# Rounding the low probability rows one slot later, a new order of GpSimd's program, and the gate product on VectorE, in a DiT block on one core

### What does this kernel compute?

```python
# x: (2, 1024, 512); W_K, W_Q, W_V: (16, 128, 512); W_O: (512, 2048)
h = _layernorm(x) * (1 + ca) + sa
k = einsum('ihd,bpd->biph', W_K, h)     # q, v alike
scores = einsum('biph,biqh->biqp', k, q)
masked = scores * mask - 1e10 * (1 - mask)          # causal
attn = softmax(masked / sqrt(128))
z = einsum('biqp,biph->biqh', attn, v)
x = x + ga * einsum('df,bqf->bqd', W_O, z_flat)     # ga: one row of 512 for each of 2 batches
h = _layernorm(x) * (1 + cb) + sb
x = x + gb * ffn(h)      # router, 6 routed and 2 shared experts
```

### Which lines change?

- ScalarE: the rounding of the low rows of unit U leaves the end of slot U and goes into slot U + 1, after the exponential of tile 4 and ahead of the rounding of z.
- GpSimd: its slot now begins with the low rows of the unit before, then splits the output weights, the value weights and the high rows, and ends with the q and k weights, of unit U + 2 where it was U + 1.
- VectorE: it multiplies the output weights by the gate row (scale_wo), between the turning of tile 6 and the maximum of tile 5. GpSimd did this before.
- SyncE: the 16 moves of the high rows are issued ahead of the load of output weights.

```diff
--- before.py
+++ after.py
@@ -379,9 +379,9 @@
 
                 if head is not None:
                     load_qk(U + 2, head)
+                move_probs(U, 1)
                 if wo_head is not None:
                     load_wo(U, wo_head)
-                move_probs(U, 1)
                 move_probs(U, 0)
                 if pair is not None:
                     load_wv(*pair)
@@ -541,14 +541,11 @@
                 nc.gpsimd.tensor_tensor(flat(wv_lo), flat(wv_raw), flat(wv_hi).bitcast(F32), ALU.subtract) \
                   .then_inc(wv_split, 1)
 
-            def split_wo(u, b, out_before):
-
-                pool.wait_ge(wo_loaded, 16 * (u + 1))
-                pool.wait_ge(ga_loaded, 16 * (b + 1))
-                nc.gpsimd.tensor_tensor(wo_raw[:, :], wo_raw[:, :], ga_row[:, :], ALU.mult).then_inc(wo_scaled, 1)
+            def split_wo(u, out_before):
+
+                pool.wait_ge(wo_scaled, u + 1)
                 if out_before is not None:
                     pool.wait_ge(bank_filled, out_before)
-                pool.wait_ge(wo_scaled, u + 1)
                 round_to(wo_hi[:, None, :], wo_raw[:, None, :]).then_inc(wo_rounded, 1)
                 pool.wait_ge(wo_rounded, u + 1)
                 nc.gpsimd.tensor_tensor(wo_lo[:, :], wo_raw[:, :], wo_hi[:, :].bitcast(F32),
@@ -560,13 +557,14 @@
                     nc.gpsimd.tensor_tensor(p_part(pT_lo, g, part), p_part(pT_lo, g, part).bitcast(F32),
                                             p_part(pT_hi, g, part).bitcast(F32), ALU.subtract).then_inc(p_lo_done, 1)
 
-            def slot(U, par, b=0, b_wo=None, pair=None):
-                split_qk(U + 1, first_of(U - 1, 1 - par) + PROJ[Q0] + 1)
-                split_wo(U - 1, b if b_wo is None else b_wo, first_of(U, par) + OUT_LOW + 4)
+            def slot(U, par, pair=None, has_qk=True):
+                split_probs(U - 1, 0)
+                split_wo(U - 1, first_of(U, par) + OUT_LOW + 4)
                 if pair is not None:
                     split_wv(pair)
                 split_probs(U, 1)
-                split_probs(U, 0)
+                if has_qk:
+                    split_qk(U + 2, first_of(U, par) + PROJ[Q0] + 1)
 
             split_qk(0, None)
             pool.wait_ge(lnT_done, DC * NG)
@@ -575,24 +573,25 @@
             split_qk(1, FIRST_Q0 + 1)
             split_wv(0)
             split_probs(0, 1)
+            split_qk(2, SECOND_Q0 + 1)
             split_probs(0, 0)
-            split_qk(2, SECOND_Q0 + 1)
-            split_wo(0, 0, None)
+            split_wo(0, None)
             split_probs(1, 1)
-            split_probs(1, 0)
+            split_qk(3, first_of(1, 1) + PROJ[Q0] + 1)
             with pool.Fori(0, TURNS) as it:
-                slot(FIRST_LOOP + 2 * it, 0, 0, pair=it + 1)
-                slot(FIRST_LOOP + 2 * it + 1, 1, 0)
-            slot(H - 2, 0, 0, pair=H // 2 - 1)
-            slot(H - 1, 1, 0)
-            slot(H, 0, 0, pair=H // 2)
-            slot(H + 1, 1, 1)
+                slot(FIRST_LOOP + 2 * it, 0, pair=it + 1)
+                slot(FIRST_LOOP + 2 * it + 1, 1)
+            slot(H - 2, 0, pair=H // 2 - 1)
+            slot(H - 1, 1)
+            slot(H, 0, pair=H // 2)
+            slot(H + 1, 1)
             with pool.Fori(0, TURNS) as it:
-                slot(SECOND_LOOP + 2 * it, 0, 1, pair=H // 2 + it + 1)
-                slot(SECOND_LOOP + 2 * it + 1, 1, 1)
-            slot(ATT - 2, 0, 1, pair=ATT // 2 - 1)
-
-            split_wo(ATT - 2, 1, SLOT_31 + OUT_LOW + 4)
+                slot(SECOND_LOOP + 2 * it, 0, pair=H // 2 + it + 1)
+                slot(SECOND_LOOP + 2 * it + 1, 1)
+            slot(ATT - 2, 0, pair=ATT // 2 - 1, has_qk=False)
+
+            split_probs(ATT - 2, 0)
+            split_wo(ATT - 2, SLOT_31 + OUT_LOW + 4)
             pool.wait_ge(ws_loaded, 32)
             pool.wait_ge(score_done, QT * ATT)
             hi, lo = w_gd[0]
@@ -602,7 +601,7 @@
               .then_inc(gd_split, 1)
             split_probs(ATT - 1, 1)
             split_probs(ATT - 1, 0)
-            split_wo(ATT - 1, 1, SLOT_31 + 14)
+            split_wo(ATT - 1, SLOT_31 + 14)
             pool.wait_ge(small_loaded, 16 * 3)
             round_to(wr_hi[:, :, :], wr_raw[:, :, :]).then_inc(wr_rounded, 1)
             pool.wait_ge(wr_rounded, 1)
@@ -724,6 +723,7 @@
                 softmax_exp(U, par, 6)
                 softmax_exp(U, par, 5)
                 softmax_exp(U, par, 4)
+                p_round(U - 1, 0)
                 z_round(at + PV_HIGH, 1, bank_of(par, PV_HIGH))
                 softmax_exp(U, par, 3)
                 softmax_exp(U, par, 2)
@@ -737,7 +737,6 @@
                 proj(Q1)
                 p_round(U, 1)
                 proj(Q0)
-                p_round(U, 0)
                 if par == 0:
                     for k in range(4):
                         v_round(at + V_PAIR + k, k, bank_of(par, V_PAIR + k))
@@ -769,7 +768,6 @@
             act.wait_ge(h1_stored, 32)
             p_round(0, 1)
             proj_round(SECOND_K1, K1, ps_x[SECOND_K1 % 4][:, :])
-            p_round(0, 0)
             proj_round(SECOND_Q1, Q1, ps_x[SECOND_Q1 % 4][:, :])
             proj_round(SECOND_Q0, Q0, ps_x[SECOND_Q0 % 4][:, :])
             slot(1, 1)
@@ -991,7 +989,14 @@
                 v.scalar_tensor_tensor(out=acc[:, t], in0=bank, scalar=rinv[:, par, t:t + 1], in1=acc[:, t],
                                        op0=ALU.mult, op1=ALU.add).then_inc(bank_emptied, 1)
 
-            def slot(U, par, low_out=True, has_next=True, low_ready=lambda: None, high_ready=lambda: None):
+            def scale_wo(u, b):
+
+                dve.wait_ge(wo_loaded, 16 * (u + 1))
+                dve.wait_ge(ga_loaded, 16 * (b + 1))
+                v.tensor_tensor(wo_raw[:, :], wo_raw[:, :], ga_row[:, :], ALU.mult).then_inc(wo_scaled, 1)
+
+            def slot(U, par, b=0, low_out=True, has_next=True, low_ready=lambda: None, high_ready=lambda: None):
+
                 at = first_of(U, par)
                 halves = rounded_before(U, par)
                 M = lambda i: row_max(U, i)
@@ -1014,6 +1019,7 @@
                     low(t)
                 low_ready()
                 T(6)
+                scale_wo(U - 1, b)
                 M(5)
                 M(4)
                 T(5)
@@ -1126,15 +1132,16 @@
                 layer_norm_stats(TG + 1, acc[:, 0:TPG])
                 dve.wait_ge(acc_loaded, 16 * (NG + 1))
 
-            slot(H + 1, 1, low_ready=x2_low)
+            slot(H + 1, 1, 1, low_ready=x2_low)
             dve.wait_ge(acc_loaded, 16 * (NG + 2))
             with dve.Fori(0, TURNS) as it:
-                slot(SECOND_LOOP + 2 * it, 0)
-                slot(SECOND_LOOP + 2 * it + 1, 1)
+                slot(SECOND_LOOP + 2 * it, 0, 1)
+                slot(SECOND_LOOP + 2 * it + 1, 1, 1)
             for pos in range(NG):
                 layer_norm_rstd(TG + pos)
-            slot(ATT - 2, 0)
-            slot(ATT - 1, 1, has_next=False)
+            slot(ATT - 2, 0, 1)
+            slot(ATT - 1, 1, 1, has_next=False)
+            scale_wo(ATT - 1, 1)
 
 
             def normalise_rest(pos, chunks=range(DC)):
```

### What does the profiler show before the change?

How to read it: one execution, slowest core, us unless ns; L and a number is a source line. 1 busy time by engine, 2 the same in 40 slices (tenths; PEclk the granted TensorE clock), 3 DMA queues, 4 the chain that set the end, 5 groups by cost and what they waited for, 6 DMA issues and landing times.

```text
span 1883.0 us, 25840 instructions
## 1 busy us (share of the span) xinstructions
PE 1729.8 (92%) x8544; PEld 1457.7 (77%) x8544; DVE 1052.4 (56%) x1780; ACT 666.7 (35%) x1329; POOL 805.2 (43%) x581
## 2 busy tenths in 40 slices
PE   6988898988989889898998989889799999999998
PEld 3677797877978778687887878778666788888886
DVE  5755666557665576565656655576755333333335
ACT  5443343433434333434343434434552111111111
POOL 2156554465544655445565445654732202211200
PEclk8999999999999999898999989999998999999999
DMA  7644335443454456444433444335510000000002
GB/s 257 209 103 103 95 100 125 109 106 87 108 123 110 108 174 184 113 119 109 107 95 100 109 117 107 102 84 146 146 45 34 6 29 34 33 0 33 0 0 89
DMA packets 80626, 181.71 MB, mean 96 GB/s; under 512 B 18855, under 2 KB 18855, under 8 KB 79550
## 3 DMA queue, kind: packets, MB, share of 16 engines
q1 hardware_dynamic: 80574, 181.04, 35.0%
HBM read 69.81 MB, written 10.50 MB: 43 GB/s over the span
## 4 chain that ended last, share of the span: by engine, by line
PE 51%; SPq 21%; DVE 13%; issue 6%; ACT 5%; DMA 3%; DVEq 0%; ACTq 0%
SPq L374 21%; PE ps_x L1328 10%; PE ps_x L1329 10%; PE ps_x L1330 10%; PE ps_s L1328 5%; PE ps_s L1397 5%; PE ps_s L1330 5%; PE ps_s L1329 5%; DVE nmax L967 3%; DVE acc L991 2%; DMA pT_lo<-turned 2%; DVE turned L977 2%; DVE ps_s L965 1%; ACT pT_hi L708 1%; ACT probs L702 1%
## 5 line engine op out<-in xcount | busy, mean ns | idle before, releaser
L560 POOL TENSOR_TENSOR pT_lo<-pT_lo,pT_hi 128x512 fp32r<-128x512 f32 (+2 forms) x320 | 365.9, 1178 | 584.1 <-ACT pT_hi L708 584.0
L702 ACT ACTIVATE probs<-ps_s,nmax 128x1024 f32<-128x1024 f32 (+7 forms) x256 | 189.4, 740 | 325.5 <-DVE nmax L967 320.3
L708 ACT ACTIVATE pT_hi<-pT_lo 128x512 fp32r<-128x512 f32 (+2 forms) x320 | 159.9, 575 | 222.4 <-DMA pT_lo<-turned 222.4
L977 DVE STREAM_TRANSPOSE turned<-probs 128x1024 f32<-128x1024 f32 (+7 forms) x256 | 193.7, 767 | 76.4 <-ACT probs L702 76.0
L1397 PE MATMUL ps_s<-k_hi,q_hi 128*128 128x384 f32 (+5 forms) x384 | 125.5, 384 | 108.6 <-ACT probs L702 104.8
L1328 PE MATMUL ps_x<-hT_hi,wqk_hi 128*128 128x512 f32 x512 | 200.1, 391 | 2.4 <-DVE hT_lo L914 2.4
L1329 PE MATMUL ps_x<-hT_lo,wqk_hi 128*128 128x512 f32 x512 | 199.5, 390 | 0.0
L1330 PE MATMUL ps_x<-hT_hi,wqk_lo 128*128 128x512 f32 x512 | 199.4, 389 | 0.0
L967 DVE TENSOR_REDUCE nmax<-ps_s 128x1 f32<-128x1024 f32 (+7 forms) x256 | 194.1, 758 | 8.7
L991 DVE SCALAR_TENSOR_TENSOR acc<-ps_x,rinv,acc 128x512 f32<-128x512 f32 x256 | 177.4, 726 | 0.0
L1397 PEld LDWEIGHTS ps_s<-k_hi,q_hi 128*128 128x128 f32 x384 | 77.5, 211 | 125.7 <-ACT probs L702 108.9
(11 more groups left out here) (171 smaller groups left out, 4098.5 us busy)
## 6 DMA issues: line engine op xcount, KB each, us to landing
pT_lo<-turned SPq DMA_DIRECT2D x512, 128.0 KB, 2.3
pT_lo<-turned SPq DMA_DIRECT2D x512, 64.0 KB, 2.0
wqk_raw<-w_attn SPq DMA_DIRECT2D x32, 512.0 KB, 3.5
wf_land<-w_routed SPq DMA_DIRECT2D x6, 1538.0 KB
wv_raw<-w_attn SPq DMA_DIRECT2D x16, 512.0 KB, 3.6
wo_raw<-w_attn SPq DMA_DIRECT2D x32, 256.0 KB, 3.0
wmod_a<-w_mod SPq DMA_DIRECT2D x4, 1024.0 KB, 10.9
acc<-x_in SPq DMA_DIRECT2D x4, 1024.0 KB, 6.9
```

The lines of the kernel that those rows point to most:

```text
L560: nc.gpsimd.tensor_tensor(p_part(pT_lo, g, part), p_part(pT_lo, g, part).bitcast(F32), p_part(pT_hi, g, part).bitcast(F32), ALU.subtract). ...
L702: nc_act.activation(probs_tile(i).rearrange("p (a n) -> p a n", n=n), score_tile(i), ACT.Exp, bias=nmax[:, i:i + 1], accum_out=rsum[:, par ...
L708: nc_act.activation(p_part(pT_hi, g, part), p_part(pT_lo, g, part).bitcast(F32), ACT.Copy) \
L977: v.transpose(turned[g][:, :, 0:i + 1, i % TPG, :].rearrange("p c j i -> p j c i"), probs_tile(i).rearrange("p (j c k) -> p j c k", c=4, k ...
```

### How long did it take before?

| | |
|---|---|
| time, median of 3 runs | 1886.37 us (1879.57 to 1887.34) |
| the profiled execution | 1884.81 us, span 1883.0 us |
| mean granted TensorE clock | 0.958 |
| TensorE busy | 1729.8 us (92%) |
| VectorE busy | 1052.4 us (56%) |
| ScalarE busy | 666.7 us (35%) |
| GpSimd busy | 805.2 us (43%) |

### What did the forecast say?

TensorE's work was taken to set the attention's pace, with a stall every second slot. Per pair, 3.3 us more wait against 5.9 us less gave 2.6 us, near 39 us over about 15 pairs, less a few: 1852 us, range 1805 to 1895.

### Faster or slower?

Slower: a run takes 1.4% more time than it did.

The changed kernel takes 1912.73 us (median, 1907.64 to 1914.87) against 1886.86 us for the kernel before on the same chips: a ratio of 1.014, with a 95% interval from 1.0104 to 1.0176. The forecast was 1852 us, so the direction was missed too. The profiled span grew from 1883.0 to 1905.8 us.

What follows compares the result with a forecast made beforehand.

Steps and rivals of the forecast that it cites:

- The freed exponential: Where an odd slot ends: the exponential of tile 7 starts 6.5 us earlier; odd-to-even passage waits 5.9 us less.
- The tight path of the low rows: After exponential 4 in every slot: later rounding and GpSimd's low rows add 3.3 us of wait to the even-to-odd passage.
- The pair that the gain was counted from: Attention slots, summed one by one: 2.6 us gained for a pair, about 15 pairs, near 39 us.
- The price of the gate product: On VectorE, ahead of exponential 5: the gate product takes some 0.65 us.
- The passages outside the loops: Passages outside the attention loops: a few us taken off the gain of near 39 us.
- The other side: Both slots: new short waits cost more or bring low clock, 2 us a pair beyond the gain, about 1915 us; slower 0.17.

### Why was the prediction wrong?

The main cause of the slower kernel is where the product of gate and output weights stands on VectorE, ahead of the row maximum of tile 5. With that product alone put back on GpSimd the changed kernel took 1870.9 us where it had taken 1912.7; with it left on VectorE but behind the turning of tile 5, 1877.1 us. Without the misplaced product the change is a gain of 0.5 to 1% (ratios 0.9955 and 0.9908 to the kernel before), where the forecast of 1852 us was one of 1.8%. A unit below is one of the 32 pieces of the attention, a slot is its part in an engine's program, and two slots, an even and an odd one, are a pair.

**The freed exponential: right.** The prediction said that the exponential of tile 7 would no longer stand behind the low rows' DMAs. In the changed kernel it starts at 873.59, as soon as its maximum is there (873.55), and TensorE's stall of 7.38 us before the third score tile is gone.

**The tight path of the low rows: right in kind, and in size partly by luck.** The prediction said that rounding the low rows later would bring new short waits in every slot, and summed 2.6 us of gain for a pair of slots; from the pair whose rows it read, 80.3 us (exponential of tile 7 at 826.38 to the second next at 906.72), that is 77.7 us. With the product on GpSimd a pair takes 77.5 to 77.8 us in the mean, and TensorE waits up to 1.4 us for the low rows in nearly every slot. But the forecast 77.7 us were to hold the product's 0.65 us in each slot as well, and the measured ones do not; as the prediction gives only the totals of its sum, up to 1.3 us of the agreement is luck. The path is costly: with the low rows rounded behind exponential 6, where ScalarE is idle, the changed kernel took 1838.1 us, 75 us less.

**The pair that the gain was counted from: wrong.** The sampled pair of the kernel before was a slow one. From unit 2 to 16 the kernel before took 551.7 us, or 78.8 for each of 7 pairs, and from 18 to 28 it took 398.9, or 79.8 for each of 5. Against 77.7 us that is 1.1 to 2.1 us for a pair, not 2.6. Over 15 pairs this takes some 17 us off the forecast gain of 39, worked out from an average of 1.5.

**The price of the gate product: wrong, and this turned the sign.** The prediction put in 0.65 us for each slot. That held in odd slots. In 13 of the 15 even ones the product took 1.84 to 1.95 us, and in each of these, and in no slot with 0.65, it ran beside GpSimd's subtraction of the q and k weights, which the new order of GpSimd had brought there. The last product, behind the slots, took 2.45 us beside subtractions of probabilities. At 0.65 us in every slot the product would have added some 21 us if all of it had been on the path; it cost 42 us. The view by tile of the changed kernel, with the shortest, median and longest duration in ns:

```profile
L996 DVE TENSOR_TENSOR wo_raw<-wo_raw,ga_row x32: 648/652/2448, 109.7 to 1349.6; 128x512 f32<-128x512 f32 x32
```

The Trainium skill, SBUF — State Buffer, section "Who interferes with whom", says that a VectorE instruction with two inputs in SBUF contends with a GpSimd instruction that reads SBUF. The trace agrees: this product has two such inputs, and it took 1.88 us beside the subtraction and 0.65 us without it.

The delay then runs through exponentials 5 and 4 to the rounding of the low rows, GpSimd's subtraction, the last product with the values and the output projection. It also came with the low clock: in the changed kernel the granted clock of the two passages between slots is 0.91 and 0.92, with the product on GpSimd 1.00 and 1.00. From unit 2 to 16 a pair takes 80.1 us with the product in its place (560.8 us for 7) and 77.5 us with it on GpSimd (542.8 us), and from 18 to 28 79.7 and 77.8 us (398.6 and 389.0 for 5). 17.7 of these 27.6 us are longer busy time of TensorE for the same matmuls, the rest is idle time. The 27.6 us are most of the 30.6 us by which the two profiled spans differ (1905.8 and 1875.2 us); the medians differ by 42 us, as the first of these executions was the fastest of its kernel and the second the slowest.

The slots show where it is dear. From the exponential of tile 7 of one unit to that of the next, units 2 to 14 and 19 to 27, mean us:

| product on VectorE, against GpSimd | even slots | odd slots |
|---|---|---|
| changed kernel | 46.4 against 44.5 | 33.7 against 33.2 |
| low rows rounded behind exponential 6 | 43.2 against 43.1 | 32.0 against 31.2 |
| order of the kernel before | 42.5 against 42.5 | 37.4 against 36.9 |

So an odd slot pays 0.5 to 0.8 us in every order. An even slot pays 1.9 us in the changed kernel and next to nothing in the other two, though with the early rounding the product takes as long there, 1.80 to 1.93 us. The long product is dear only on the tight path of the low rows. In the two even slots of the changed kernel in which it took 0.65 us, units 18 and 30, the slot was 0.6 us longer than with the product on GpSimd. That speaks for the longer duration as the larger part of the 1.9 us, but two slots do not show it. By whole kernels the product costs 42 us in the changed kernel, 18 us with the low rows rounded early and 13 us in the order of the kernel before.

**The passages outside the loops: sized too small.** The prediction took off a few us. The change of batch, units 16 to 18, grew from 86.3 to 96.0 us. There VectorE waits for a reload of acc that SyncE issues behind the 32 moves (9.5 us before, 9.6 us after). The moves began at 756.50 before and at 765.02 after, behind a load of output weights that waits for GpSimd's later split; counted from unit 16's exponential that is 7.6 us later, and their issue took 22.3 us where it had taken 20.5. From unit 28 on 12.3 us more went (127.0 against 120.9, and 585.1 against 578.9); the last gate product on VectorE waited 4.66 us for its load and took 2.45 us, yet with it on GpSimd the stretch behind unit 31 was only 1.4 us shorter. What makes up the rest was not tried. The start, up to unit 2, was 8.1 us shorter. Outside the loops this leaves 14.0 us more than before in the changed kernel, and 11.0 us with the product on GpSimd. One run bears on it: with ScalarE's rounding at its old place and the product on VectorE, the new orders of GpSimd and SyncE cost 19.5 us (1921.1 against 1901.6 us), 11.2 us of them behind unit 31. They were not undone alone in the changed kernel.

**The other side was named, with too small a chance.** The prediction gave as the strongest way to a slower kernel that the new short waits in both slots bring the low clock in both, at about 1915 us. The traces show short waits and the low clock in both slots, and 1912.7 us. That the time came so near is luck in part: in the loops the changed kernel lost only 8.8 us to the kernel before (959.4 against 950.6 us), and the rest of the loss lies outside them. And the waits alone do not do it: with the product on GpSimd they stayed, and the kernel was faster than the one before.

### What carries over to other kernels?

When a stall is removed by moving work later, write down what every engine does in the new window: the late rounding here had up to 1.4 us of wait behind it in nearly every slot, while ScalarE idled over 5 us just before exponential 5. A small operation handed to another engine is priced by its place in that engine's chain and by what the neighbour engine does at that moment, not by its own duration: here a product of 0.65 us, done 32 times, cost 42 us in one place and 6 us behind the turning of tile 5. Take the period to be beaten from the mean over many slots, not from the one pair that was read closely.

### What did the runs show of the hardware?

The same VectorE product, 128 x 512 with both inputs in SBUF, took 0.65 us alone and 1.84 to 1.95 us where a GpSimd subtraction over 128 x 1024 ran beside it. It ended 0.54 us behind that subtraction (881.58 against 881.04), while the subtraction kept its 2.40 us. In the order of the kernel before it started later beside the same subtraction, took 1.34 us, and again ended 0.54 us behind it (553.20 against 552.66). So in these two cases it lost what was left of the subtraction when it started.

A wait of 1.34 us for the low rows was followed by matmuls at the low clock in the changed kernel (0.63 us for 512 columns at 852.21) and by matmuls at the high one with the product on GpSimd (0.39 us). The wait alone doesn't decide it, and what does stays open. The timeline of TensorE with the product on GpSimd:

```profile
867.30 0.50 PE L1336 MATMUL ps_x<-pT_hi,v_hi 128*128 128x512 f32 x1 [1.34 <-POOL pT_lo L562]
867.63 0.39 PE L1337 MATMUL ps_x<-pT_lo,v_hi 128*128 128x512 f32 x1
```

The Trainium skill, TensorE: Matmul & The Clock Gate, section "The HAM clock gate (the "warmup" mystery)", says that the clock has only two states, 1.2 and 2.4 GHz, and that recent activity sets which. The trace agrees on the two states, with 0.63 and 0.39 us for one form of matmul.
